# Storing key and query parts in three groups instead of two in a fused attention and mixture-of-experts kernel

**Profiler page.** One profiled execution on the slowest core, in us unless ns is written; L12 is line 12 of the kernel. 1 busy time (PEld: TensorE's weight loads), 2 busy tenths in 40 slices (PEclk: granted clock), 3 DMA queues, 4 the chain that ended last, 5 costly groups with the idle time before them and its releaser, 6 DMA issues.

```text
span 439.7 us, 9480 instructions
## 1 busy us (share of the span) xinstructions
PE 388.1 (88%) x3337; PEld 274.4 (62%) x3337; DVE 268.0 (61%) x594; ACT 207.0 (47%) x426; POOL 125.9 (29%) x168
## 2 busy tenths in 40 slices
PE   5999999999999999778979999999998984887640
PEld 5699999999999999535323444444446531675530
DVE  0544444443544434748967899999748980388870
ACT  2233333324333343377026778778676110488850
POOL 8740000000000000436201011111415076158885
PEclk9699999999999999999997999999999899799965
DMA  5342244432344371017960333233000024611000
GB/s 152 95 176 88 95 174 176 176 115 76 161 176 176 134 220 79 1 56 172 341 212 17 80 78 78 76 75 72 10 26 0 2 97 142 178 47 38 31 26 5
DMA packets 36282, 45.38 MB, mean 103 GB/s; under 512 B 6225, under 2 KB 29361, under 8 KB 35996
## 3 DMA queue, kind: packets, MB, share of 16 engines
q1 hardware_dynamic: 34780, 41.80, 30.5%
q0 software_dynamic: 1472, 3.18, 2.0%
HBM read 18.52 MB, written 26.84 MB: 103 GB/s over the span
## 4 chain that ended last, share of the span: by engine, by line
PE 62%; POOL 11%; DVE 9%; issue 6%; ACT 5%; DMA 5%; SPq 1%; POOLq 0%; ACTq 0%; DVEq 0%
PE PS L873 8%; PE PS L952 6%; PE PS L724 6%; PE PS L743 5%; PE PS L748 5%; PE PS L710 5%; PE PS L761 5%; PE PS L767 5%; POOL out L652 4%; PE PS L857 4%; POOL sorted_rows L634 3%; PE PS L880 2%; ACT ARENA L1102 2%; POOL RSX L643 2%; PE PS L734 2%
## 5 line engine op out<-in xcount | busy, mean ns | idle before, releaser
L1102 ACT ACTIVATE ARENA<-PS 128x512 f32<-128x512 f32 (+2 forms) x99 | 58.7, 595 | 108.6 <-PE PS L724 43.4
L1223 ACT ACTIVATE PT<-PS 128x512 f32<-128x512 f32 x128 | 69.9, 601 | 42.0 <-PE PS L952 41.6
L1444 DVE TENSOR_REDUCE NM<-PS 128x4 f32<-128x1024 f32 x66 | 78.4, 1212 | 5.8 <-PE PS L857 5.1
L555 POOL TENSOR_SCALAR VE<-MV 128x4 f32<-128x4 f32 x4 | 0.8, 196 | 155.2 <-DVE MV L1383 155.1
L873 PE MATMUL PS<-PT,VS 128*32 128x256 f32 x512 | 42.2, 402 | 0.2 <-ACT PT L1223 0.2
L1346 DVE TENSOR_TENSOR ARENA<-PS,IDN 128x512 f32<-128x512 f32 x24 | 16.6, 692 | 38.2 <-PE PS L748 38.2
L885 PE MATMUL PS<-XT,IDN 128*128 128x512 f32 (+1 forms) x82 | 37.8, 593 | 2.1 <-issue 2.1
L952 PE MATMUL PS<-STK 51*128 51x256 bf16 x256 | 36.6, 279 | 2.8 <-DMA STK<-shifts 1.2
L1355 DVE COPY ARENA<-PS 128x512 f32<-128x512 f32 x22 | 15.2, 692 | 26.8 <-PE PS L767 26.8
L1341 DVE TENSOR_TENSOR ARENA<-PS,MASK 128x512 f32<-128x512 f32 x24 | 15.6, 687 | 24.6 <-PE PS L735 24.6
L584 POOL CAST SH<-SHF 16x128 bf16<-16x128 f32 x16 | 4.5, 283 | 81.2 <-DVE SHF L1455 81.2
(11 more groups left out here) (228 smaller groups left out, 740.4 us busy)
## 6 DMA issues: line engine op xcount, KB each, us to landing
sorted_rows<-PT SPq DMA_DIRECT2D x20, 780.0 KB, 4.7
ARENA<-in_lw SPq DMA_DIRECT2D x12, 321.0 KB
STK<-key_rows SPq DMA_DIRECT2D x18, 192.0 KB, 3.3
STK<-query_rows SPq DMA_DIRECT2D x18, 192.0 KB, 3.8
ARENA<-sorted_rows SPq DMA_DIRECT2D x22, 130.0 KB, 2.3
key_rows<-ARENA SPq DMA_DIRECT2D x6, 384.0 KB, 7.4
query_rows<-ARENA SPq DMA_DIRECT2D x6, 384.0 KB, 8.8
W<-in_w SPq DMA_DIRECT2D x2, 1024.0 KB, 6.4
```

Source lines behind the costliest of these rows:

```text
L1102: copy = lambda out, in_: nc.scalar.activation(out, in_, ACT.Copy)
L1223: nc.scalar.activation(PT[:, (2 * j + k) % 4], PS[:, 4 + k, :].rearrange("p (h t) -> p h t", h=2), ACT.Exp).then_inc(s_exp, 1)
L1444: nc.vector.tensor_reduce(NM[:, slot, j // 4, :, h:h + 2, j % 2], PS[:, 2 * (j % 2):2 * (j % 2) + 2, :].rearrange("p g (h t) -> p g h t", ...
```

**Starting point.**

| what | value |
|---|---|
| time, median of 3 runs (lowest, highest) | 438.73 us (438.46, 440.99) |
| time of the profiled execution | 441.93 us |
| span of the profiled execution | 439.7 us |
| TensorE busy | 388.1 us, 88% of the span |
| VectorE, ScalarE, GpSimd busy | 268.0, 207.0, 125.9 us |
| chain that ended last: TensorE, GpSimd, VectorE, DMA | 62%, 11%, 9%, 5% |
| store of key parts and of query parts of six batches, 384 KB each, issue to landing | 7.4 and 8.8 us |
| load of a batch's keys and queries, 2 x 192 KB each, issue to landing | 3.3 and 3.8 us |
| granted TensorE clock, 220 to 222 us and 230 to 232 us | 1.00 and 0.50 |
| DMA traffic, 228 to 230 us and 230 to 232 us | 218 and 180 GB/s |

**Reference program.**

```python
q = (src @ q_w).reshape(b, s, h, hd).transpose(0, 2, 1, 3)
k = (src @ k_w).reshape(b, s, h, hd).transpose(0, 2, 1, 3)
v = (src @ v_w).reshape(b, s, h, hd).transpose(0, 2, 1, 3)
scores = jnp.einsum('bhqd,bhkd->bhqk', q, k) / np.float32(np.sqrt(hd))
scale = jax.nn.sigmoid(jnp.einsum('bhsd,hd->bhs', q, scale_w)) * 2.0
scores = scores * scale[..., None]
aw = jax.nn.softmax(scores, axis=-1)
out = jnp.einsum('bhqk,bhkd->bhqd', aw, v).transpose(0, 2, 1, 3).reshape(b, s, d)
...
```

**Modification.** The parts are stored in groups of 2, 2 and 4 batches. The third group's stores are issued behind the shifts of batch 0 and the loads of batch 2; the first shift half of batch 1 follows it. The code of sp_step(0, 0) is written out for this. Both later groups count on the second semaphore, whose final value is 24 stores.

```diff
--- before.py
+++ after.py
@@ -437,17 +437,17 @@
             sp.dma_start(LNW[:], fw["lnw"]).then_inc(s_we, 16)
 
             def store_rows(parts, part, d, src, half):
-                t = (slice(0, 2 * T), slice(2 * T, B * T))[half]
+                t = (slice(0, 2 * T), slice(2 * T, 4 * T), slice(4 * T, B * T))[half]
                 for r in range(len(parts)):
                     if parts[r] == part:
-                        sp.dma_start(d[HD * r:HD * (r + 1), :, t].rearrange("d h t -> h d t"), src[:, part, t]).then_inc(s_scr[half], 16)
+                        sp.dma_start(d[HD * r:HD * (r + 1), :, t].rearrange("d h t -> h d t"), src[:, part, t]).then_inc(s_scr[min(half, 1)], 16)
 
             def store_parts(half):
                 for part, ready in enumerate((s_k1, s_k2, s_k3)):
-                    sp.wait_ge(ready, (1, 4)[half])
+                    sp.wait_ge(ready, (1, 2, 4)[half])
                     store_rows(KPARTS, part, sck, KP, half)
                 for part, ready in enumerate((s_q1, s_q2, s_q3)):
-                    sp.wait_ge(ready, (1, 4)[half])
+                    sp.wait_ge(ready, (1, 2, 4)[half])
                     store_rows(QPARTS, part, scq, QP, half)
 
             def load_rows(stack, d, n, slot):
@@ -490,8 +490,15 @@
                 load_shift(b + 1, (c + 1) % NSLOT, 0)
                 store_shift(b + 1, (c + 1) % NSLOT, 1)
 
+            load_shift(0, 0, 1)
             sp.wait_ge(s_scr[1], 16 * 12)
-            sp_step(0, 0)
+            load_keys(2, 2)
+            load_queries(2, 2)
+            store_parts(2)
+            store_shift(1, 1, 0)
+            load_shift(1, 1, 0)
+            store_shift(1, 1, 1)
+            sp.wait_ge(s_scr[1], 16 * 24)
             with sp.Fori(0, 2) as i:
                 for u in range(3):
                     sp_step(i, 1 + u)
@@ -607,7 +614,7 @@
                     pool_step(i, 1 + u)
 
             pool.wait_ge(s_we, 16 * 8)
-            pool.wait_ge(s_scr[1], 16 * 12)
+            pool.wait_ge(s_scr[1], 16 * 24)
             pool.wait_ge(s_x1[0], 2)
             pool.wait_ge(s_x1[1], 2)
             nc.gpsimd.tensor_tensor(X1B, XN, ROWS[:, 3, :].unsqueeze(1).broadcast_to([P, NT, C]), ALU.add).then_inc(s_xb, 1)
```

**Effect.** New time over old: 1.0141, so slower.

The kernel takes 445.43 us after the change (four executions, 444.14 to 446.42) where it took 438.6 us before: the ratio is 1.0141, with a 95% interval of 1.0112 to 1.0170, or 6.2 us of 438.6 (4.9 to 7.5); the medians themselves lie 6.8 us apart. There are as many matmuls and bytes as before; TensorE is busy for 388.3 us where it was busy for 388.1.

A forecast was written before the change was run, and what follows sets the result against it. The prediction took TensorE, waiting for shifts behind stores in the one SyncE queue, to set the time, later batches following serially: 438.7 us plus 1.4 (later batch 1) and 2.7 (clock fall), 4.1 together, gives 442.8 us, range 437 to 446.

The forecast's parts named there:

- The queue ahead of batch 1's shift: SyncE's queue: batch 1's first shift, ready near 232, issued behind twelve stores by about 237, landed near 240.9, loaded near 242.7.
- What the change was to take away: Start of batch 0: direct gain 1.3 us as the shift comes earlier; clock probably holds, batch 0 about 11.5 us, not 13.5.
- The later start of batch 1: TensorE at batch 1: idle over 4 us after batch 0 ends at 238, starting 1.4 us later than the 241.29 before.
- The clock in batch 1: TensorE in batch 1: after the longer idle time the granted clock falls to 0.50, costing about 2.7 us more.
- the same kind of fall at batch 0: TensorE in batch 0: clock of 0.50 before the change, expected to hold after it; about 11.5 us instead of 13.5.
- The sum: Whole kernel: 1.4 us for batch 1's later start and 2.7 us for the clock, 4.1 us slower than 438.7.

**Why the prediction was right on direction and range, and where its steps missed.**

**The cause.** The change makes TensorE wait 4.93 us at the start of batch 1, for that batch's first shift half (the negated maxima of its scores, which go through DRAM). The shift is ready at 233.1 us, is issued only at 238.03 behind twelve late stores (8.8 us of issuing), and lands 3.65 us later instead of 1.4, since their bytes are ahead of it. With the clock down in the first steps of batch 1 this made the attention stage 6.3 us longer than in an execution of the kernel before that waits for no shift; the measured loss is 6.2 us (445.43 us, ratio 1.0141). That these two numbers are so close is in part chance: the two executions traced took 446.42 and 437.01 us, and 3.0 us of their difference lie outside the stage. Three runs bear the cause out. With half the bytes in the late stores the wait was 2.35 us and the time 444.0 us, which the noise does not separate from 445.43; with half of the late stores moved behind the shift, 2.00 us and 442.4 us, which is clear of it; with the clock held at its full level by matmuls whose result nobody reads, over this wait and over an idle stretch of 2.66 us near 197 us, the time was still 443.9 us, 1.2% above before. So the wait is most of the loss in the stage and the clock about one microsecond.

**The queue ahead of batch 1's shift: right.** The prediction had the shift issued by about 237, landed near 240.9 and TensorE started at 242.7, after over 4 us of idle time. Measured were 238.03, 241.68, 243.52 and 4.93 us. To forecast when a small store behind others lands in this queue, sum the issue times of all that SyncE must issue first (8.8 us here), then the time of the bytes that are still in flight (3.65 us to landing). The Trainium skill, page "DMA: Bandwidth & Descriptors", section "Queues, rings and completion order", says that SyncE owns one ring on each DMA engine, and that descriptors of a ring are consumed in its order; the trace agrees, with 3.65 us to landing behind the stores and 1.4 us in an empty queue.

**What the change was to take away: wrong.** The prediction took the 1.23 us wait at batch 0 and the low clock behind it (batch 0 in 13.5 us) from one trace and counted both as gained, about 3.3 us, against the cost. Those are real in that trace, but in a second trace, of an execution of 437.0 us, the kernel before did not wait for batch 0's shift, ran batch 0 at full clock in 10.9 us and started batch 1 at 237.86 us, not 241.29. The clock fell earlier there, at 199 us, so that TensorE came to batch 0 1.7 us later while the stores ran on, and the shift was there in time. In such an execution there is nothing to gain. That most executions are like it is inferred: 20 of 25 timed ones are near it in time and mean clock (436.4 to 440.6 us, 0.958 to 0.968), but only this one was traced. The prediction also added a difference read against an execution of 441.93 us to the median of 438.7 us. The sign to look for was there: the profiled execution took 441.93 us, longer than each of the three timed ones (438.46 to 440.99). The later start of batch 1, forecast at 1.4 us, is 2.2 us against the trace that the prediction rested on (2.8 when both are counted from the first matmul of the attention stage) and, counted from that matmul, 5.1 us against the second. Without the 3.3 us that it took for gained, the prediction's own terms would have made it 4.7 us.

**The clock in batch 1: right mechanism, wrong size.** The fall was forecast to cost 2.7 us, as if the whole low stretch lay in busy steps. It cost 1.1 us: the granted clock was down already from 240 to 244 us, at 0.73 and 0.50, while TensorE waited anyway, and only the first two steps (1.08 us for matmuls with the values that take 0.64 at full clock) paid for it. For the same kind of fall at batch 0 the prediction had counted 2.0 us; the two traces of before show 2.6 (batch 0 in 13.5 against 10.9 us).

**The sum.** 1.4 and 2.7 us were forecast, 5.1 and 1.1 us are what the traces show. The two misses have opposite signs and offset each other in part; that 442.8 us lies within 1% of 445.4 is in this respect luck.

**What the change would have had to heed.** The old order hides its later twelve issues ahead of batch 0's first shift: in the first trace of before they end at 216.75 us, and SyncE then waits until 219.68 for the shift. Splitting the group doubles its issues: with the three groups all issued in the old place, ahead of batch 0's shift, that shift went out at 224.96 instead of 219.68 us, TensorE waited 1.78 us, and the kernel took 443.4 us, a loss of 1.0% by the split alone.

**What stays open.** No run takes the wait away altogether, so it is not shown that the loss would go with it. The three runs with waits of 1.8 to 2.4 us lost 2.9 to 4.7 us by their ratios; in their traces the attention stage is 2.3 to 4.5 us longer than in the second trace of before. From the end of the stage to the end of the span the six traces of kernels with split stores take 108.0 to 109.2 us, and the two of the kernel before 105.8 and 107.3, so a part of the loss may lie there. The granted clock differs in that part from trace to trace (from 360 to 400 us it is 0.87 after the change and 0.96 in the second trace of before, from 335 to 360 us it is 1.00 and 0.93), and no run isolates what the split has to do with it.

**What to carry to other kernels.**

Before counting a wait as a gain, ask whether the profiled execution is like most: compare its own time and mean clock with the timed executions, and where it lies above them all, read the same wait in a second trace. A transfer that is split and put off still has to pass through its queue: price the issues (0.67 to 0.73 us for each of these stores, nearly whatever its size) and look for the small, urgent transfer that will stand behind them. Here a shift half of 12 KB, made at 233.1 us and wanted at 238.6, was held up by stores whose data is read back only from 258 us on.

**What the runs showed of the hardware.**

- The cost of issuing hardly follows the bytes: twelve stores of 256 KB took 8.8 us of SyncE's queue, twelve of 128 KB in the same place 8.0 us.
- The same program lost clock at different places in two executions: once at 229 to 236 us, once at 199 to 202 us. The second fall came behind 2.66 us of idle time; in the other trace the same idle time left the clock at 1.00. The mean granted clock was 0.951 and 0.964. The Trainium skill, page "TensorE: Matmul & The Clock Gate", Part 1, says of the start of a kernel that the same kernel can run different numbers of matmuls at the low clock from one execution to the next; the two traces show the like in the middle of one.
- A fall of the clock can be free: of the two traces of the kernel before, the one that lost 1.7 us near 200 us has the shorter attention stage (152.46 against 154.65 us), because the stores caught up meanwhile, so that TensorE had no wait for the shift and no fall behind it.
